# The odd half of a chunk's Toeplitz product: one 32-bit product of 128 columns, or three fp32r products of 128 columns

## The chip, the core and the metric

The program runs on one core of one Trainium2 chip. The metric is device time in microseconds (us) from start to end of one execution of the program. The engines are named as the profile names them: PE is TensorE's matmul, PEld its weight load (it overlaps PE), DVE is VectorE, ACT is ScalarE, POOL is GpSimd, SP is SyncE, which here only issues DMAs.

## The reference

`x` has the shape (B, H, T) = (128, 128, 2048), in float32. Two residual layers follow each other:

```python
W = weights[condition]                      # 16 matrices of 128 x 128, one picked per batch row
x = x + einsum('bct,bcd->bdt', x, W)        # layer 0
u_m = x * mask                              # mask: t < length[b]
K = 2 * Re(sum_n Cs[h,n] * exp(dtA[h,n] * t))      # one kernel of 2048 taps per channel h, N = 64 modes
y = causal_convolution(u_m, K) + u_m * D    # the reference does it with an FFT
x = x + y * mask                            # layer 1
```

Layer 1 is a causal convolution along time, with another kernel for each of the 128 channels.

## The kernel before

**Layer 0** multiplies one batch row at a time (a 128x128 matrix from `w_all`, with the identity already added, against 128x512 columns) and writes the result, `x1`, to a scratch in DRAM. Rows of the first half of time come first, in the set-up stretch; those of the second half are made in between the channels of layer 1.

**Layer 1** goes by channels. Time is cut into two segments of 1024 steps, each segment into 4 chunks of 256 steps (`CHUNK`, `NCH` = 4), each chunk into two blocks of 128 steps (`P`). For one channel and one segment the 128x1024 tile (batch by time) is loaded, turned by TensorE in 8 blocks (`turn`, L877 to L884), and kept as `u`, with time on the partitions. Output of a chunk is the sum of two products: the Toeplitz matrix of the first 256 taps on the chunk's own input (`from_chunk`), and a matrix of modes on the state that the chunks before left behind (`from_state`). States go from chunk to chunk through `drive` (all chunks' contribution at once) and `advance` (one 128x128 product after the other). The first segment's 128 channels run first, 124 of them with one row of layer 0 each (`row_in_parts`) and with the making of the matrices of a later channel (`make_mats`). The second segment's 128 channels have neither; they load what the first kept.

**Precision.** A 32-bit product is made in one of two ways. `mm` on 32-bit tiles is one call, which the trace shows as two weight loads and two matmuls. `split_mm` (L899 to L903) works on halves: each operand is held as a rounded part (`_hi`, type fp32r) and a remainder (`_lo`), and three calls make hi*hi, hi*lo and lo*hi; each such call is one weight load and one matmul. ScalarE makes the `_hi` tiles, VectorE subtracts to make the `_lo` tiles.

**A chunk in `from_chunk`.** The weights are a block of `u` (128 time steps by 128 batch rows), the moving operand is the Toeplitz matrix. The even block meets all 256 columns (L942, `split_mm`). The odd block is 128 steps later, so that it only reaches the second 128 columns of the output, by the first 128 columns of the same matrix (L943, `mm` on the 32-bit tiles `u_odd` and `toep`). Both accumulate in the same PSUM bank, where `from_state` adds the rest later.

**Order of the work.** Each engine runs its own list in program order and waits on counters. On TensorE a channel is: `drive`, then for each chunk c `advance(c)`, `from_chunk(c)`, `from_state(c - 1)`, with the turning of the next channel's tile and `make_mats` behind chunk 0 and the two halves of a row of layer 0 behind chunks 1 and 3. On ScalarE a channel is: state 1, the halves of the next row's operands, `keep_u` of the next channel's first bank, state 2, `keep_u` of its second bank, state 3, and the rest. `keep_u` (L604 to L608) reads a bank of four turned blocks and writes the two odd ones to `u_odd` (L607, 32 bits) and all four to `u_hi` (L608); `split_u` on VectorE then writes all four blocks of `u_lo`. `drive` waits until `u_lo` is complete (L917), and TensorE waits for the halves of the Toeplitz matrix ahead of chunk 0 (L959).

Of the kernel before, what the change touches and what calls it, by code (L numbers as in the profile page):

```python
# [28 lines left out]
B, H, T = 128, 128, 2048  # L29
P = 128  # L30
N = 64
NCOND = 16
CHUNK = 256
# [3 lines left out]
NBLK = SEG // P  # L37
# [31 lines left out]
def s4d_program(nc, x, cond, length, weights, log_dt, c_in, log_a_real, a_imag, d_in, const_in, out):  # L69
    fp32, fp32r, int32, uint8 = mybir.dt.float32, mybir.dt.float32r, mybir.dt.int32, mybir.dt.uint8  # L70
    ALU = mybir.AluOpType
    ACT = mybir.ActivationFunctionType
# [7 lines left out]
    with ctx:  # L80
        def sb(name, shape, dt=fp32):
            return ctx.enter_context(nc.sbuf_tensor(name, shape, dt))
# [13 lines left out]

        u_hi = [sb(f"u_hi{i}", [P, NBLK, B], fp32r) for i in range(2)]
        u_lo = [sb(f"u_lo{i}", [P, NBLK, B], fp32r) for i in range(2)]
        u_odd = [sb(f"u_odd{i}", [P, NBLK // 2, B]) for i in range(2)]
        w_all = sb("w_all", [P, NCOND, P])  # L100
        w_sel = [sb(f"w_sel{i}", [P, P]) for i in range(SLOTS)]
        const = sb("const", [P, NCONST])
# [27 lines left out]
        toep = [sb(f"toep{i}", [P, CHUNK]) for i in range(SLOTS)]  # L130
        t_hi = [sb(f"t_hi{i}", [P, CHUNK], fp32r) for i in range(SLOTS)]
        t_lo = [sb(f"t_lo{i}", [P, CHUNK], fp32r) for i in range(SLOTS)]
# [383 lines left out]
        def _(act):  # L516
# [87 lines left out]
            def keep_u(k, j, q):  # L604
                act.wait_ge(u_made, k * NQ + (q + 1))
                blocks = t_bank[q][:, :].rearrange("s (k b) -> s k b", b=B)
                nc.scalar.activation(u_odd[j % 2][:, 2 * q:2 * q + 2, :], blocks[:, 1::2, :], ACT.Copy)  # L607
                nc.scalar.activation(u_hi[j % 2][:, 4 * q:4 * q + 4, :], blocks, ACT.Copy).then_inc(u_half, 1)  # L608

            def keep_s(seg, k, j, c):  # L610
# [20 lines left out]
            for q in range(NQ):  # L631
                keep_u(0, 0, q)
# [5 lines left out]
            def channels(g, seg, with_rows):  # L638
                for j in range(SLOTS):
# [10 lines left out]
                    if after:  # L650
                        keep_u(k + 1, j1, 0)
                    keep_s(seg, k, j, 2)
                    if after:
                        keep_u(k + 1, j1, 1)
# [199 lines left out]
        def _(pe):  # L854
            mm = nc.tensor.matmul
# [43 lines left out]
            def split_mm(to, w_hi, w_lo, m_hi, m_lo, start, stop):  # L899

                mm(to, w_hi, m_hi, start=start, stop=False, skip_group_check=True)  # L901
                mm(to, w_hi, m_lo, start=False, stop=False, skip_group_check=True)  # L902
                return mm(to, w_lo, m_hi, start=False, stop=stop, skip_group_check=True)  # L903
# [33 lines left out]
            def chunk_columns(c):  # L937
                return y_bank[c // 2][:, (c % 2) * CHUNK:(c % 2 + 1) * CHUNK]

            def from_chunk(k, j, c):  # L940
                i, y = j % 2, chunk_columns(c)
                split_mm(y, u_hi[i][:, 2 * c, :], u_lo[i][:, 2 * c, :], t_hi[j][:, :], t_lo[j][:, :], start=(c % 2 == 0), stop=False)  # L942
                mm(y[:, P:CHUNK], u_odd[i][:, c, :], toep[j][:, 0:P], start=False, stop=True, skip_group_check=True)  # L943

            def from_state(seg, k, j, c):
                pe.wait_ge(s_split, splits_before(seg, k) + (c + seg))
# [4 lines left out]
            def channels(g, seg, with_rows):  # L951
                for j in range(SLOTS):
                    k = g * SLOTS + j
                    j1, j2 = (j + 1) % SLOTS, (j + 2) % SLOTS
                    after, then = later(g, j, seg, 1), later(g, j, seg, 2)
                    drive(seg, k, j)
                    if seg == 1:
                        pe.wait_ge(mats_ready, mats_before(1, k) + 2)
                    pe.wait_ge(toep_split, k + 1)  # L959
                    pe.wait_ge(e_split, k + 1)  # L960
                    for c in range(NCH):
                        if c >= 1 - seg and c < NCH - seg:
                            advance(seg, k, j, c)
                        if c % 2 == 0 and not (isinstance(k, int) and k == 0):
                            pe.wait_ge(y_taken, k * NQ + (c // 2 - 1))
                        from_chunk(k, j, c)
                        if c - 1 >= 1 - seg:
                            from_state(seg, k, j, c - 1)
                        if c == 0 and after:
                            pe.wait_ge(x1_loaded[j1], after[2] * 16 + 16)  # L970
                            for q in range(NQ):
                                turn(k + 1, j1, q)
                        if c == 0 and then and then[0] == 0:
                            make_mats(k + 2, j2)
                        if with_rows and c % 2:
                            row_in_parts(k, j, c // 2)
                    from_state(seg, k, j, NCH - 1)
# [46 lines left out]
```

## Time and profile before

| | |
|---|---|
| three runs | 2365.02 us median, 2339.96 to 2377.55 us |
| profiled execution | 2353.96 us, its span 2352.0 us, so 2.0 us lie around the span |
| granted TensorE clock, mean | 0.994 |
| busy share of the span | PE 93%, PEld 80%, DVE 86%, ACT 70%, POOL 56% |
| 16 DMA engines | 276 GB/s on average |

The profile is one execution. Busy time is the time in which at least one instruction of the engine is recorded. Matmuls overlap each other in these records (the next one starts before the last has ended), so the pace of TensorE is read from start to start. The start of a channel's product and the start of the same product one channel later give the time of a channel. A weight load has records of its own (PEld). In the list of waits, each row says who waited on whom, for how long in total, how many times, and the longest.

### The profile page before, as it was taken

The numbers are of one execution on the slowest core, as the hardware profiler recorded it, in microseconds if no ns is written. First come the engines' busy times: TensorE is split into PE (matmuls) and PEld (weight loads), VectorE is DVE, ScalarE is ACT, GpSimd is POOL, SyncE is SP. The second block draws the span as 40 slices with busy tenths as digits, with TensorE's granted clock in tenths as the row PEclk, the third lists the DMA queues.
The fourth block names the chain that finished last, engine by engine and source line by source line (L and its number), as shares of the span: only waits on it lengthen the run. The fifth ranks groups of instructions, "written<-read, shape, count | busy, mean of one in ns | idle before, by whom it ended". The sixth has DMA issues, their size and how long they took to land.

```text
span 2352.0 us, 61812 instructions
## 1 busy us (share of the span) xinstructions
PE 2197.0 (93%) x15101; PEld 1892.2 (80%) x15101; DVE 2016.7 (86%) x4125; ACT 1646.6 (70%) x4865; POOL 1321.2 (56%) x1864
## 2 busy tenths in 40 slices
PE   6766677999999999999999999999999999999999
PEld 2222223888888888888888888889999999999999
DVE  4999201999999999999999999989999999999997
ACT  4545545777777777777777777767767677776776
POOL 0994501777777777777777777634343343434332
PEclk9999999999999999999999999999999999999999
DMA  8999899888888888888898888767777777777776
GB/s 325 410 349 353 304 360 360 277 289 297 283 293 295 295 289 296 290 292 293 290 301 291 293 283 298 267 210 223 217 221 219 221 222 218 222 219 221 220 221 193
DMA packets 278052, 648.07 MB, mean 276 GB/s; under 512 B 31362, under 2 KB 146308, under 8 KB 278020
## 3 DMA queue, kind: packets, MB, share of 16 engines
q1 hardware_dynamic: 259012, 578.49, 76.0%
q10 hardware_dynamic: 19008, 69.21, 7.3%
q8 instruction: 13, 0.21, 0.0%
q14 instruction: 19, 0.16, 0.0%
HBM read 328.82 MB, written 318.77 MB: 275 GB/s over the span
## 4 chain that ended last, share of the span: by engine, by line
PE 38%; POOL 31%; issue 18%; ACTq 5%; DMA 3%; ACT 3%; POOLq 1%; DVE 1%; SPq 1%; DVEq 0%
POOL x_lo L495 14%; PE bank L901 7%; PE bank L902 7%; PE bank L903 7%; POOL outer L470 6%; PE bank L870 6%; PE bank L943 5%; POOL e_mat L475 4%; POOL e_rev L477 4%; PE bank L935 4%; ACTq L527 4%; PE bank L883 3%; POOL w_lo L492 2%; POOL par L467 2%; ACT w_sel L528 1%
## 5 line engine op out<-in xcount | busy, mean ns | idle before, releaser
L795 DVE TENSOR_TENSOR u_lo<-bank,u_hi 128x512 fp32r<-128x512 f32 x512 | 349.5, 683 | 78.0 <-ACT u_hi L608 74.2
L467 POOL COPY par<-table 128x72 f32 (+1 forms) x256 | 102.2, 399 | 541.0 <-PE bank L903 475.5
L495 POOL TENSOR_TENSOR x_lo<-row_x,x_hi 128x256 fp32r<-128x256 f32 x496 | 398.0, 833 | 0.0
L943 PE MATMUL bank<-toep,u_odd 128*128 128x128 f32 x2048 | 394.8, 274 | 0.0
L552 ACT ACTIVATE row_y<-bank 128x512 f32<-128x512 f32 x512 | 303.9, 594 | 115.0 <-PE bank L870 114.5
L870 PE MATMUL bank<-row_x,w_sel 128*128 128x512 f32 x528 | 271.7, 640 | 119.3 <-ACT w_sel L528 91.1
L807 DVE COPY_PREDICATED decay<-mask,bank 128x512 f32<-128x512 uint8 x512 | 375.9, 734 | 0.7 <-PE bank L903 0.6
L617 ACT ACTIVATE state<-bank 128x128 f32<-128x128 f32 x768 | 214.6, 279 | 220.6 <-PE bank L935 122.3
L901 PE MATMUL bank<-t_hi,u_hi 128*128 128x256 f32 x1024 | 354.4, 346 | 7.5 <-DVE decay L807 7.5
L870 PEld LDWEIGHTS bank<-row_x,w_sel 128*128 128x128 f32 x528 | 93.3, 196 | 295.1 <-issue 153.4
L470 POOL TENSOR_TENSOR outer<-par 128x256 f32<-128x256 f32 x512 | 317.3, 641 | 20.5
L943 PEld LDWEIGHTS bank<-toep,u_odd 128*128 128x128 f32 x2048 | 315.7, 190 | 0.0
L901 PE MATMUL bank<-e_hi,s_hi 128*128 128x256 f32 x896 | 307.9, 344 | 4.2 <-DVE s_lo L801 3.0
L608 ACT ACTIVATE u_hi<-bank 128x512 fp32r<-128x512 f32 x512 | 302.3, 590 | 0.0
L801 DVE TENSOR_TENSOR s_lo<-state,s_hi 128x128 fp32r<-128x128 f32 x768 | 260.8, 340 | 43.8 <-ACT s_hi L620 42.9
L903 PE MATMUL bank<-t_hi,u_lo 128*128 128x256 f32 x1024 | 288.1, 281 | 0.0
L902 PE MATMUL bank<-t_lo,u_hi 128*128 128x256 f32 x1024 | 287.3, 281 | 0.0
L935 PE MATMUL bank<-state,r_mat 128*128 128x128 f32 x1280 | 273.1, 295 | 3.5 <-ACT state L617 0.8
L620 ACT ACTIVATE s_hi<-state 128x128 fp32r<-128x128 f32 x768 | 238.6, 311 | 24.3
L902 PE MATMUL bank<-e_lo,s_hi 128*128 128x256 f32 x896 | 252.9, 282 | 0.0
L903 PE MATMUL bank<-e_hi,s_lo 128*128 128x256 f32 x896 | 252.3, 282 | 0.0
L883 PE MATMUL bank<-eye_r,tile_r 128*128 128x128 f32 x2048 | 225.8, 253 | 10.4 <-DMA decay<-x_scratch 9.7
(146 smaller groups left out, 5930.5 us busy)
## 6 DMA issues: line engine op xcount, KB each, us to landing
row_x<-in_x SPq DMA_DIRECT2D x256, 512.0 KB, 6.5
decay<-x_scratch SPq DMA_DIRECT2D x256, 512.0 KB, 5.6
out<-decay SPq DMA_DIRECT2D x256, 512.0 KB, 3.5
x_scratch<-row_y ACTq DMA_DIRECT2D x132, 512.0 KB, 6.2
x_scratch<-row_y SPq DMA_DIRECT2D x124, 512.0 KB, 3.7
toep<-k_scratch SPq DMA_DIRECT2D x256, 128.0 KB, 4.9
k_scratch<-k_pad SPq DMA_DIRECT2D x128, 192.0 KB, 4.8
b_scratch<-b_whole SPq DMA_DIRECT2D x128, 128.0 KB, 3.4
```

The source lines that it names most:

```text
L470: pool.tensor_tensor(outer[:, n, :].rearrange("p (a b) -> p a b", b=LOW), par[j][:, p0:p0 + LOW].unsqueeze(2).to_broadcast([P, LOW, LOW]), ...
L495: last = pool.tensor_tensor(x_lo[i][:, cols], row_x[j][:, cols], x_hi[i][:, cols].bitcast(fp32), ALU.subtract)
L552: nc.scalar.activation(row_y[j][:, q * BANK:(q + 1) * BANK], from_bank[:, :], ACT.Copy).then_inc(row_taken, 1)
L608: nc.scalar.activation(u_hi[j % 2][:, 4 * q:4 * q + 4, :], blocks, ACT.Copy).then_inc(u_half, 1)
L795: v.tensor_tensor(u_lo[j % 2][:, blocks, :], t_bank[q][:, :].rearrange("s (k b) -> s k b", b=B), u_hi[j % 2][:, blocks, :].bitcast(fp32), ...
L807: v.copy_predicated(tile[j][:, cols], mask[:, seg * SEG + q * BANK:seg * SEG + (q + 1) * BANK], y_bank[q][:, :]).then_inc(y_taken, 1)
L870: mm(to_bank[:, :], w_sel[j][:, :], row_x[j][:, q * BANK:(q + 1) * BANK], start=True, stop=True).then_inc(row_made, 1)
L901: mm(to, w_hi, m_hi, start=start, stop=False, skip_group_check=True)
L902: mm(to, w_hi, m_lo, start=False, stop=False, skip_group_check=True)
L903: return mm(to, w_lo, m_hi, start=False, stop=stop, skip_group_check=True)
L935: mm(s_bank[j % 2][:, c * P:(c + 1) * P], r_mat[j][:, :], whole[:, :], start=False, stop=True, skip_group_check=True).then_inc(s_made, 1)
L943: mm(y[:, P:CHUNK], u_odd[i][:, c, :], toep[j][:, 0:P], start=False, stop=True, skip_group_check=True)
```

## The change

The odd block's product is made from the halves that exist already: `u_hi`, `u_lo` of the odd block as weights, the first 128 columns of `t_hi`, `t_lo` as the moving operand, in three calls. `u_odd` and the ScalarE copy that fills it are gone. Nothing else is edited; no wait is added, removed or moved.

```diff
-        u_odd = [sb(f"u_odd{i}", [P, NBLK // 2, B]) for i in range(2)]
...
             def keep_u(k, j, q):
                 act.wait_ge(u_made, k * NQ + (q + 1))
                 blocks = t_bank[q][:, :].rearrange("s (k b) -> s k b", b=B)
-                nc.scalar.activation(u_odd[j % 2][:, 2 * q:2 * q + 2, :], blocks[:, 1::2, :], ACT.Copy)
                 nc.scalar.activation(u_hi[j % 2][:, 4 * q:4 * q + 4, :], blocks, ACT.Copy).then_inc(u_half, 1)
...
             def from_chunk(k, j, c):
                 i, y = j % 2, chunk_columns(c)
                 split_mm(y, u_hi[i][:, 2 * c, :], u_lo[i][:, 2 * c, :], t_hi[j][:, :], t_lo[j][:, :], start=(c % 2 == 0), stop=False)
-                mm(y[:, P:CHUNK], u_odd[i][:, c, :], toep[j][:, 0:P], start=False, stop=True, skip_group_check=True)
+                split_mm(y[:, P:CHUNK], u_hi[i][:, 2 * c + 1, :], u_lo[i][:, 2 * c + 1, :], t_hi[j][:, 0:P], t_lo[j][:, 0:P], start=False, stop=True)
```

## Rows read from the trace of the kernel before

**Rows 1.** The page's granted TensorE clock in 40 slices of the span.
```profile
PEclk9999999999999999999999999999999999999999
```

**Rows 2.** By stage: window, us, busy PE, PEld, DVE, ACT, POOL (instructions), clock, DMA.
```profile
400.00:1480.00 1080.00, 1059.45 (x7441) 942.77 (x7442) 1005.23 (x2037) 840.29 (x2524) 797.14 (x1195) 1.00 0.87 292
...
1545.00:2340.00 795.00, 791.46 (x6591) 788.10 (x6590) 727.76 (x1643) 558.50 (x1773) 306.80 (x500) 1.00 0.74 220
```

**Rows 3.** The same view of the odd product's line L943 alone: PE, PEld.
```profile
400.00:1480.00 1080.00, 184.94 (x960) 147.74 (x960) 1.00 0.87 292
1545.00:2340.00 795.00, 195.29 (x1013) 156.26 (x1012) 1.00 0.74 220
```

**Rows 4.** Waits of PEld, first segment (400 to 1480): who, on whom, us, times, longest.
```profile
PEld bank L935 <- ACT state L617: 33.2, 83, 0.6
PEld bank L901 <- DVE s_lo L801: 13.7, 50, 0.6
PEld bank L901 <- DVE t_lo L790: 9.9, 11, 1.5
```

**Rows 5.** All waits of PE, then of PEld, in the second segment (1545 to 2340).
```profile
PE bank L883 <- DMA decay<-x_scratch: 3.2, 4, 1.7
...
PEld bank L883 <- issue: 5.2, 9, 1.9
```

**Rows 6.** Timeline of PE, second segment: start us, duration us, engine, line, operation.
```profile
2002.94 0.28 PE L902 MATMUL bank<-t_lo,u_hi 128*128 128x256 f32 x1
2003.06 0.28 PE L903 MATMUL bank<-t_hi,u_lo 128*128 128x256 f32 x1
2003.18 0.39 PE L943 MATMUL bank<-toep,u_odd 128*128 128x128 f32 x2
2003.32 0.36 PE L901 MATMUL bank<-e_hi,s_hi 128*128 128x256 f32 x1
```

**Rows 7.** Timeline of PEld in the same stretch.
```profile
2002.94 0.19 PEld L903 LDWEIGHTS bank<-t_hi,u_lo 128*128 128x128 f32 x1
2003.06 0.31 PEld L943 LDWEIGHTS bank<-toep,u_odd 128*128 128x128 f32 x2
2003.29 0.19 PEld L901 LDWEIGHTS bank<-e_hi,s_hi 128*128 128x128 f32 x1
```

**Rows 8.** Timeline around a late load in the first segment, PE and PEld.
```profile
906.91 0.39 PE L901 MATMUL bank<-e_hi,s_hi 128*128 128x256 f32 x1
907.13 0.28 PE L902 MATMUL bank<-e_lo,s_hi 128*128 128x256 f32 x1
...
906.91 0.19 PEld L901 LDWEIGHTS bank<-e_hi,s_hi 128*128 128x128 f32 x1 [0.24 <-DVE s_lo L801]
```

**Rows 9.** Timeline of 32-bit products of 512 columns in the set-up stretch.
```profile
210.15 1.98 PE L870 MATMUL bank<-row_x,w_sel 128*128 128x512 f32 x4 [0.45 <-ACT w_sel L528]
...
210.68 0.19 PEld L870 LDWEIGHTS bank<-row_x,w_sel 128*128 128x128 f32 x1 [0.24 <-ACT row_y L552]
211.11 0.19 PEld L870 LDWEIGHTS bank<-row_x,w_sel 128*128 128x128 f32 x1 [0.24 <-issue]
```

**Rows 10.** Timeline of PEld: the eight transposes of a channel.
```profile
2000.61 0.77 PEld L883 LDWEIGHTS bank<-eye_r,tile_r 128*128 128x128 f32 x8
```

**Rows 11.** Groups of weight loads by line, whole span: count, busy us, mean ns.
```profile
L943 PEld LDWEIGHTS bank<-toep,u_odd 128*128 128x128 f32 x2048 | 315.7, 190 | 0.0
...
L883 PEld LDWEIGHTS bank<-eye_r,tile_r 128*128 128x128 f32 x2048 | 195.0, 141 | 17.8 <-issue 15.1 <-DMA decay<-x_scratch 0.4
L903 PEld LDWEIGHTS bank<-t_hi,u_lo 128*128 128x128 f32 x1024 | 192.4, 188 | 0.0
```

**Rows 12.** Timeline of ACT in one channel of the first segment.
```profile
903.45 0.36 ACT L607 ACTIVATE u_odd<-bank 128x256 f32<-128x256 f32 x1
903.72 0.59 ACT L608 ACTIVATE u_hi<-bank 128x512 fp32r<-128x512 f32 x1
904.19 0.28 ACT L617 ACTIVATE state<-bank 128x128 f32<-128x128 f32 x1
```

## The prediction

> **What bounds the kernel now.** I first read the clock: it is at nine tenths or more in each of the 40 slices [rows 1], so nothing in the two channel stages comes from a slow TensorE. Then I read the busy time by stage. In the second segment PE is busy 791 of 795 us, in the first 1059 of 1080 [rows 2]. Records of matmuls overlap, so a high share alone proves little; I look for what PE waits for. In the second segment all waits of PE and PEld together are 8.4 us [rows 5]: TensorE sets the time there. In the first segment the weight loads wait 33.2 us for ScalarE's state and 13.7 us for VectorE's `s_lo` [rows 4]; TensorE is the bound there with some slack that others cause. VectorE is next: 1005 of 1080 us [rows 2].
>
> The time of a channel follows from the odd product's own count, 8 matmuls per channel (4 chunks, two passes each): 960 matmuls are 120 channels, so 1080 / 120 = 9.00 us in the first segment; 1013 are 126.6 channels, so 795 / 126.6 = 6.28 us in the second [rows 3].
>
> **What an odd product costs now.** Its first pass starts at 2003.18 [rows 6]. The product behind it, L901, waited for its load, so I take its true start from its successor: L902 starts at 2003.52, less the 0.12 that a 256-column call takes (2003.06 to 2003.18), gives 2003.40. The odd product holds TensorE for 0.22 us, two passes of 0.11.
>
> Two limits could make a pass 0.11, and the forecast hangs on which one holds for the new calls. One is columns: 32-bit passes of 512 columns go at (211.11 - 210.68) = 0.43 us [rows 9], which is 0.107 for 128 columns; fp32r calls are twice as fast, 0.12 for 256 columns, 0.06 for 128. The other is the weight load. L943's two loads are recorded as one row of 0.31 with 0.19 each [rows 7], so the second starts 0.12 after the first, at 2003.18, where the first pass starts; the load behind them starts at 2003.29, 0.11 later. A load thus starts only when the product before it has started: one load ahead, never two. How long a product must wait for its load when nothing else holds it is seen at a late one: at 906.91 both the load and its product L901 stand, after 0.24 us of idle time; the product's record is 0.39 instead of the usual 0.28, and the next starts as if it had begun at 907.01 to 907.02 [rows 8]. So a load takes about 0.11 us before its product can run, whatever the number of columns. The loads of the halves are the same length as those of the 32-bit blocks, 188 ns against 190 [rows 11].
>
> **The change, part by part.** *The odd product.* Three calls of 128 columns stream 0.06 us each, but each brings a load of 0.11 us that can't be hidden behind 0.06. I take 0.11 us per call: 0.33 instead of 0.22, so +0.11 us per chunk and +0.44 us per channel. The trace has no fp32r product of 128 columns that is not a transpose, so I bound the call from both sides: not under the load's 0.105 (the rows' last digit), not above the 0.12 of a call with twice the columns. That is 0.315 to 0.36 per chunk, +0.38 to +0.56 us per channel. I take 0.11, as that is what L943's loads show in the same place. Loads that go faster, and calls that are no faster than 32-bit ones, are rivals below.
>
> *Waits.* None is added. The halves of the Toeplitz matrix are already awaited ahead of chunk 0, `u_lo` ahead of `drive`, and the even product just before uses both.
>
> *The ScalarE copy.* Two copies a channel go. Each delays what is behind it by 0.27 us (903.45 to 903.72 from start to start) [rows 12], so `u_hi` of a bank comes 0.27 earlier, the state behind it too, and the second bank and state 0.54. In the second segment nobody on the path waits for that: ScalarE is busy 559 of 795 us there [rows 2], and no wait of PE or PEld names it [rows 5]. It is worth nothing. In the first segment it removes what TensorE waits for, while TensorE itself reaches `advance(2)` 0.22 us later and `advance(3)` 0.33 later than now. The longest wait for a state is 0.6 [rows 4], so with both moves I take all 33.2 us as gone, and half of the 13.7 us for `s_lo`, since that stands on VectorE behind its own full list: 40 us together. Bounds: nothing, or all 46.9.
>
> *The freed tile.* `u_odd` was read by nobody else; no DMA touches it. Nothing.
>
> **The sum.** Second segment: 128 x 0.44 = 56, less half of the 8.4 us of waits that a slower TensorE would hide: +52 us (bounds 49 - 8 = 41, and 72). First segment: 128 x 0.44 = 56, less 40: +16 us (bounds 49 - 47 = 2, and 72). Set-up and end have no odd products but the last channel's. Together +68 us on the profiled execution's own 2354 us (span 2352 and 2 around it): 2422. The runs' median lies 11 us above that execution, which is less than their spread of 38; I round up to 2425. The bounds give 2397 and 2498, the likeliest case's own range.
>
> **The rivals.** Written for a call of s us, the sum is 2354 + 1024 x (3s - 0.22) - 44. With 2% (47 us, about what a measurement of this kernel can tell from no change), it is slower from s = 0.103 on and faster below s = 0.073. My 0.11 lies near the first, so part of my own case, where more waits vanish than I took, falls within 2%.
>
> *Rival 1: loads at the transposes' pace; no change.* The eight transposes have fp32r tiles of 128 columns, and their loads take 0.77 in all with 0.14 for one [rows 10], (0.77 - 0.14) / 7 = 0.09 from start to start. With s = 0.09: 3 x 0.09 = 0.27, +0.05 per chunk, 51 us, less 44: 2361. Against it: a transpose's load is recorded at 141 ns, that of a half of `u` at 188 [rows 11]; it is another kind of load. The Trainium skill would put the pace lower still: "TensorE: Matmul & The Clock Gate", section "Back-to-back issue gap", gives about 81 ns per product in a sustained stream of load and product at 128 columns. By that the sum would be an estimated 2334. The rows here show 0.11 for a load with its product outside the transposes [rows 7, 8], so I don't follow it. Chance 0.12.
>
> *Rival 2: columns alone; faster.* If loads could run two ahead of their products, a call would take its 0.06: 3 x 0.06 = 0.18, -0.04 per chunk, -41 us, and with 44 us of waits gone 2269; VectorE, at 727.76 / 126.6 = 5.75 us per channel of the second segment [rows 2, 3], would still fit under the 6.12 left. It decides from s = 0.073 down. Against it: the load behind L943's second pass starts only as that pass does [rows 7], and a load by itself keeps its product for 0.11 [rows 8]. Chance 0.06.
>
> *Rival 3: narrow fp32r calls are not fast; much slower.* The change would then not do what it says: each call would cost like the 32-bit product of its size, 0.22 us. 3 x 0.22 = 0.66, +0.44 per chunk, 451 us in all, less some 50 of waits: 2755. For it: no fp32r product in the trace is narrower than 256 columns but the transposes, so full pace at 128 is not shown. Against it: the transposes, narrow and on fp32r tiles, have one load each, 2048 for 256 channels of eight [rows 11], and run at 0.09. Chance 0.12.
>
> **How the numbers follow.** My case has 0.70: 0.58 slower by over 2%, and 0.12 within 2%, where the first segment gives back all its waits and the call costs 0.105. With the rivals: faster 0.06; within 2% 0.12 + 0.12 = 0.24; slower 0.58 + 0.12 = 0.70. The range leaves out rival 3 and rival 2, 0.18: from 2350, just under rival 1's 2361, to 2498, the end of my own case.
>
> **What the profile would show.** L943's rows are gone, and L901, L902 and L903 each have 1024 products of 128x128 with `u_hi` or `u_lo`, one load each; PE has 1024 more instructions. The three starts lie 0.11 apart, and from the first to the true start of the next product is 0.33. A channel of the second segment takes 6.28 + 0.42 = about 6.70 us, one of the first about 9.1. ScalarE's L607 group (two rows a channel) is gone, and the loads' waits on `state` with it. I am wrong if the narrow calls start 0.09 or 0.06 apart (rivals 1, 2), if they have two loads or 0.22 from start to start (rival 3), or if the first segment's channel grows by the full 0.44 although the waits on `state` are gone: then another wait has come in their place, and VectorE's `s_lo` would be the first to look at.

## The result, and the profile after

| | before | changed |
|---|---|---|
| median of 4 runs each | 2363.93 us (2339.96 to 2377.55) | 2397.99 us (2391.96 to 2408.62) |
| profiled execution, its span | 2353.96, 2352.0 us | 2391.96, 2390.0 us |
| PE instructions | 15101 | 16125 |

The ratio of the runs is 1.0179, with a 95% interval from 1.0133 to 1.0225: slower, by 34 us in the medians and 38 us between the two profiled executions. The interval leaves out 1, so it is slower; but it reaches across the 2% that was named as what a measurement can tell, so on which side of that it lies is open.

Where the 38 us are is read from an instruction that runs once per channel. ScalarE copies the last state of a channel to `edge` in the first segment, and halves that edge in the second. The view of tile `edge` gives the first and the last start of each, 127 channels apart. First the kernel before, then the changed one (duration in ns as min/median/max, then first and last start in us).

```profile
L617 ACT ACTIVATE edge<-bank x128: 259/280/288, 414.2 to 1545.1; 128x128 f32<-128x128 f32 x128
L625 ACT ACTIVATE s_hi<-edge x128: 310/312/315, 1545.8 to 2342.6; 128x128 fp32r<-128x128 f32 x128
```

```profile
L615 ACT ACTIVATE edge<-bank x128: 254/278/288, 409.6 to 1532.5; 128x128 f32<-128x128 f32 x128
L623 ACT ACTIVATE s_hi<-edge x128: 311/312/313, 1533.7 to 2380.1; 128x128 fp32r<-128x128 f32 x128
```

The second segment went from 796.8 to 846.4 us (6.27 to 6.66 us per channel): +49.6 us. The first went from 1130.9 to 1122.9 us (8.90 to 8.84): -8.0 us. The set-up stretch was 4.6 us shorter in this execution. That is chance: in the runs below whose set-up stretch is the changed kernel's, the first `edge` comes anywhere from 405.8 to 424.7. So the whole loss, and more, is in the second segment.

There TensorE's timeline shows why. One chunk of the changed kernel (start us, duration us), PE and then PEld:

```profile
2004.55 0.28 PE L901 MATMUL bank<-t_hi,u_lo 128*128 128x256 f32 x1
2004.67 0.23 PE L899 MATMUL bank<-t_hi,u_hi 128*128 128x128 f32 x1
2004.73 0.27 PE L900 MATMUL bank<-t_lo,u_hi 128*128 128x128 f32 x1
2004.84 0.28 PE L901 MATMUL bank<-t_hi,u_lo 128*128 128x128 f32 x1
2004.95 0.33 PE L899 MATMUL bank<-e_hi,s_hi 128*128 128x256 f32 x1
2005.12 0.28 PE L900 MATMUL bank<-e_lo,s_hi 128*128 128x256 f32 x1
```

```profile
2004.55 0.19 PEld L899 LDWEIGHTS bank<-t_hi,u_hi 128*128 128x128 f32 x1
2004.67 0.19 PEld L900 LDWEIGHTS bank<-t_lo,u_hi 128*128 128x128 f32 x1
2004.78 0.19 PEld L901 LDWEIGHTS bank<-t_hi,u_lo 128*128 128x128 f32 x1
2004.89 0.19 PEld L899 LDWEIGHTS bank<-e_hi,s_hi 128*128 128x128 f32 x1
2005.00 0.19 PEld L900 LDWEIGHTS bank<-e_lo,s_hi 128*128 128x128 f32 x1
```

The first narrow call's load starts at 2004.55, as the call before it does, and its product starts 0.12 later, at 2004.67. From there the loads follow each other every 0.11 us (2004.67, 2004.78, 2004.89, 2005.00). The second narrow call is recorded 0.06 us after the first, the time of the first call's columns, but has to wait for its load. The odd product starts at 2004.67; the product behind it truly starts 0.12 before its successor's 2005.12, at 2005.00. That is 0.33 us, where the 32-bit product took 0.22 [rows 6, 7].

In the first segment the wait list of the weight loads (400 to 1480: us, times, longest) is nearly empty. This is the whole of it, 11.5 us, where [rows 4] had 33.2 us on the state, 13.7 on `s_lo` and 9.9 on `t_lo`. [rows 4] shows three of seven rows; the seven come to 76.1 us. PE's own list, which went from 18.9 to 4.8 us, comes on top.

```profile
PEld bank L899 <- DVE t_lo L788: 4.0, 3, 1.7
PEld bank L881 <- issue: 3.8, 10, 0.6
PEld bank L899 <- issue: 3.1, 7, 0.6
PEld bank L899 <- DVE decay L805: 0.6, 2, 0.3
```

In the second segment the waits of PE and PEld go from the 8.4 us of [rows 5] to 5.8 (1534 to 2380). All of these lie in its first 26 us; from 1560 to 2375 there is not one wait: TensorE runs through.

### The profile page after: what moved, and what is told of

Same layout as the page of the kernel before. It is cut to its first block, busy times and chain, and to the rows that moved or that the text cites. A ratio compares the mean times of both kernels' runs of the same rounds, so it can differ in the third digit from the quotient of the medians.

```text
span 2390.0 us, 63348 instructions
## 1 busy us (share of the span) xinstructions
PE 2248.1 (94%) x16125; PEld 1999.2 (84%) x16125; DVE 2038.5 (85%) x4125; ACT 1550.2 (65%) x4353; POOL 1288.8 (54%) x1864
## 4 chain that ended last, share of the span: by engine, by line
PE 48%; POOL 26%; issue 14%; ACTq 4%; DMA 3%; ACT 3%; POOLq 1%; DVE 1%; SPq 0%; DVEq 0%
POOL x_lo L494 12%; PE bank L901 11%; PE bank L900 11%; PE bank L899 11%; PE bank L868 6%; POOL outer L469 5%; PE bank L933 4%; PE bank L881 4%; ACTq L526 3%; POOL e_mat L474 3%; POOL e_rev L476 3%; POOL w_lo L491 2%; ACT w_sel L527 1%; ACT row_y L551 1%; POOL par L466 1%
## 5 line engine op out<-in xcount | busy, mean ns | idle before, releaser
L899 PE MATMUL bank<-t_hi,u_hi 128*128 128x256 f32 (+1 forms) x2048 | 586.3, 286 | 4.0 <-DVE decay L805 3.7
L901 PE MATMUL bank<-t_hi,u_lo 128*128 128x256 f32 (+1 forms) x2048 | 571.2, 279 | 0.0
L900 PE MATMUL bank<-t_lo,u_hi 128*128 128x256 f32 (+1 forms) x2048 | 569.2, 278 | 0.0
L799 DVE TENSOR_TENSOR s_lo<-state,s_hi 128x128 fp32r<-128x128 f32 x768 | 307.2, 400 | 114.5 <-ACT s_hi L618 104.6
L899 PEld LDWEIGHTS bank<-t_hi,u_hi 128*128 128x128 f32 x2048 | 388.6, 190 | 14.2 <-DVE t_lo L788 5.3
L466 POOL COPY par<-table 128x72 f32 (+1 forms) x256 | 65.8, 257 | 613.5 <-PE bank L901 552.6
L900 PEld LDWEIGHTS bank<-t_lo,u_hi 128*128 128x128 f32 x2048 | 391.9, 191 | 5.1
L901 PEld LDWEIGHTS bank<-t_hi,u_lo 128*128 128x128 f32 x2048 | 389.0, 190 | 0.0
L899 PE MATMUL bank<-e_hi,s_hi 128*128 128x256 f32 x896 | 284.4, 317 | 0.0
L933 PE MATMUL bank<-state,r_mat 128*128 128x128 f32 x1280 | 255.9, 281 | 0.0
```

Source lines behind the costliest of these rows:

```text
L799: v.tensor_tensor(s_lo[c][:, :], whole[:, :], s_hi[c][:, :].bitcast(fp32), ALU.subtract).then_inc(s_split, 1)
L933: mm(s_bank[j % 2][:, c * P:(c + 1) * P], r_mat[j][:, :], whole[:, :], start=False, stop=True, skip_group_check=True).then_inc(s_made, 1)
```

## The experiments

Times per channel come from the same two ACT rows as above, (last start - first start) / 127. "Ratio" is against the kernel before, in runs on the same chip. Each time of a segment is from one trace. How far such times repeat can be seen where the narrow calls are the same or nearly so: with three calls of 128 or 64 columns the second segment took 846.4, 843.5 and 847.1 us in three kernels, the first 1122.9 and 1126.2 in the two of them that make no copy. A difference of 3 to 4 us says nothing, then, and one of 9 us is not far above that.

### Does a narrow call cost its load or its columns?

The three odd products over 64 columns, and over 256:

```diff
-split_mm(y[:, P:CHUNK],  u_hi[...], u_lo[...], t_hi[j][:, 0:P],  t_lo[j][:, 0:P],  ...)
+split_mm(y[:, P:P + 64], u_hi[...], u_lo[...], t_hi[j][:, 0:64], t_lo[j][:, 0:64], ...)    # 64 columns
+split_mm(y,              u_hi[...], u_lo[...], t_hi[j][:, :],    t_lo[j][:, :],    ...)    # 256 columns
```

> The changed kernel with the three odd products over 64 columns instead of 128 (the other 64 columns of the odd half are left out). Theory A, a call costs its weight load: starts still 0.11 us apart, a channel of the second segment stays at 6.64 us within 0.05, total within 15 us of the changed kernel. Rival C, a narrow call costs columns at some slower rate (0.11 us for 128 columns): 0.055 us less per call, 0.66 us less per channel, 5.98 us, total about 150 us less.

> The changed kernel with the three odd products over all 256 columns of the chunk (what they add to the even half doesn't belong there). Theory A, a call costs the longer of its weight load and its columns: a call of 256 columns is 0.118 us against the load's 0.11, so a channel of the second segment goes from 6.64 to 6.66 to 6.75 us, twice the columns for nearly nothing. Rival C, narrow calls cost by columns: 0.11 us more per call, 1.3 us more per channel, near 8 us.

With 64 columns the second segment, by the view of `edge`, takes

```profile
L623 ACT ACTIVATE s_hi<-edge x128: 311/312/313, 1552.1 to 2399.2; 128x128 fp32r<-128x128 f32 x128
```

847.1 us, 6.67 us per channel: what it takes with 128 columns (6.66). In the timeline of PEld one chunk looks as before, with the three narrow calls' loads at 0.13, 0.10 and 0.11 from each other and from the next:

```profile
2004.31 0.19 PEld L899 LDWEIGHTS bank<-t_hi,u_hi 128*128 128x128 f32 x1
2004.44 0.19 PEld L900 LDWEIGHTS bank<-t_lo,u_hi 128*128 128x128 f32 x1
2004.54 0.19 PEld L901 LDWEIGHTS bank<-t_hi,u_lo 128*128 128x128 f32 x1
2004.65 0.19 PEld L899 LDWEIGHTS bank<-e_hi,s_hi 128*128 128x128 f32 x1
```

With 256 columns the second segment takes

```profile
L623 ACT ACTIVATE s_hi<-edge x128: 311/312/313, 1579.3 to 2437.4; 128x128 fp32r<-128x128 f32 x128
```

858.1 us, 6.76 per channel, 0.01 over what I expected. Four times the columns cost 0.09 us per channel, 12 calls, under 0.01 us a call. Theory A holds: an fp32r call of 64 or 128 columns costs its weight load, 0.11 us, and at 256 columns the columns' own 0.12 has drawn level. A fixed cost of 0.11 us for any call would look the same in these two runs; against it stand the transposes of 128 columns, which go at 0.09 each with their shorter loads [rows 10, 11]. No run kept the narrow products and left out their loads. The total with 256 columns, 2449.27 us in one run, and its first segment, 1159.5 us, can't be set beside the others: on that chip the kernel before takes 2411.41 us. The total with 64 columns was 2411.05 us in its one run, 19 over the changed kernel's profiled execution and outside the 15 that I expected; it lies ahead of and outside the second segment, the first ran 1126.2 us against 1122.9 and the set-up was 15 us longer (its first `edge` at 424.7 instead of 409.6).

### What was the copy worth?

The changed kernel with the copy back (nobody reads it), and the kernel before without it:

```diff
 # copy back, in the changed kernel
+nc.scalar.activation(u_odd[j % 2][:, 2 * q:2 * q + 2, :], blocks[:, 1::2, :], ACT.Copy)
 # no copy, in the kernel before
-nc.scalar.activation(u_odd[j % 2][:, 2 * q:2 * q + 2, :], blocks[:, 1::2, :], ACT.Copy)
-mm(y[:, P:CHUNK], u_odd[i][:, c, :], toep[j][:, 0:P], start=False, stop=True, skip_group_check=True)
+mm(y[:, P:CHUNK], u_hi[i][:, 2 * c + 1, :].bitcast(fp32), toep[j][:, 0:P], start=False, stop=True, skip_group_check=True)
```

> The changed kernel with ScalarE's 32-bit copy of u's odd blocks put back (written, read by nobody). Theory A, the copy's place on ScalarE is what cost the first segment its waits: TensorE's loads wait for the state again, a channel of the first segment goes from 8.89 to 9.05 to 9.25 us, the second segment stays at 6.64, total 20 to 40 us over the changed kernel. Rival B, the waits vanished only because TensorE itself got slower and reaches them later: the copy is free, first segment 8.9 us, total as the changed kernel within 10 us.

> The kernel before without the copy; its odd product stays one 32-bit product (two loads, two passes) but reads the rounded half of u as 32-bit weights, so that the remainder of u's odd blocks is left out of the result. Theory A: the copy's removal alone is a gain that the three products ate: a channel of the first segment falls from 9.00 to 8.4 to 8.6 us, one of the second from 6.28 to 6.2 to 6.28, total 50 to 75 us under the kernel before. Rival B (the copy is hidden): no change, within 10 us.

With the copy back: 2414.34 us, ratio 1.0213 (1.0171 to 1.0254). The view of `edge`, and below it the first rows of the loads' waits in the first segment:

```profile
L617 ACT ACTIVATE edge<-bank x128: 257/283/289, 418.8 to 1558.6; 128x128 f32<-128x128 f32 x128
L625 ACT ACTIVATE s_hi<-edge x128: 311/312/313, 1559.4 to 2402.9; 128x128 fp32r<-128x128 f32 x128
```

```profile
PEld bank L935 <- ACT state L617: 9.9, 39, 0.4
PEld bank L901 <- DVE t_lo L790: 8.2, 7, 1.9
...
PEld bank L901 <- DVE s_lo L801: 2.7, 12, 0.5
```

The first segment takes 1139.8 us (8.97 per channel), 16.9 more than without the copy, the second 843.5 (6.64). Neither theory had it whole. The copy is not free (B), but the waits on the state come back to 9.9 us only, not to 33.2, and those on `s_lo` to 2.7, not to 13.7. Most of them went with the copy in place, because TensorE comes later: the three products by themselves cost the first segment 1139.8 - 1130.9 = 8.9 us, and the second 843.5 - 796.8 = 46.7.

Without the copy and with the 32-bit product (which leaves out the remainder of `u`'s odd blocks): 2340.55 us, ratio 0.9926 (0.9882 to 0.9970).

```profile
L615 ACT ACTIVATE edge<-bank x128: 254/278/287, 405.8 to 1527.7; 128x128 f32<-128x128 f32 x128
L623 ACT ACTIVATE s_hi<-edge x128: 311/312/315, 1528.6 to 2323.7; 128x128 fp32r<-128x128 f32 x128
```

```profile
PEld bank L899 <- DVE t_lo L788: 21.8, 16, 2.1
PEld bank L899 <- DVE s_lo L799: 21.7, 65, 0.8
...
PEld bank L933 <- ACT state L615: 7.4, 28, 0.3
```

The first segment takes 1121.9 us (8.83), 9.0 less than before: a gain, but not the 50 to 75 us of theory A. The waits on the state are nearly gone (33.2 to 7.4), and waits on `t_lo` (9.9 to 21.8) and `s_lo` (13.7 to 21.7) have come instead. The state was the first thing late, not the thing that set the pace. That theory of mine fell here. Set beside the changed kernel, which has no copy either, this run also gives the price of the three products without the copy: 1122.9 - 1121.9 = 1.0 us in the first segment, 846.4 - 795.1 = 51.3 in the second.

### The copy moved to where ScalarE waits

```diff
 def keep_u(k, j, q):
-    nc.scalar.activation(u_odd[...], blocks[:, 1::2, :], ACT.Copy)
     nc.scalar.activation(u_hi[...], blocks, ACT.Copy).then_inc(u_half, 1)
...
+def keep_odd(k, j):                                  # at the end of the channel's list
+    for q in range(NQ):
+        act.wait_ge(u_ready, k * NQ + (q + 1))
...
+        nc.scalar.activation(u_odd[...], blocks[:, 1::2, :], ACT.Copy).then_inc(u_kept, 1)
...
+                        if c == 0:
+                            pe.wait_ge(u_kept, k * NQ + NQ)
                         from_chunk(k, j, c)
```

> The kernel before with the 32-bit copy kept but moved to the end of the channel's list on ScalarE, behind VectorE's read of the same bank, where ScalarE waits for TensorE anyway; the odd product stays 32-bit. Theory A: same gain as without the copy, first segment 8.4 to 8.6 us per channel, second 6.2 to 6.3, total 50 to 75 us under the kernel before. Rival B, the copy costs ScalarE's time wherever it stands, or chunk 0 now waits for it: first segment at 9.0 or above, total not under the kernel before.

2352.67 us, ratio 0.9944 (0.9906 to 0.9982): a little under both kernels, and within 2% of the kernel before: 11 us in the medians (2363.22 for the kernel before on that chip) where theory A had asked for 50 to 75. First segment 1128.7 us (8.89), second 793.2. TensorE's list of waits in the first segment now has a row that was not there:

```profile
PE bank L910 <- ACT u_odd L614: 15.7, 16, 1.9
```

So part of the gain went into a wait of chunk 0 for the moved copy. The largest row of the loads' waits there, 45.1 us, is put down to "issue", which names no cause. Of the versions that compute everything, this is the fastest that was run.

### What holds the first segment near 8.8 us?

With the copy gone the channel stays at 8.83 us, while TensorE waits. VectorE in turn waits there for `t_hi` (57.0 us, 400 to 1480), which waits for the load of the Toeplitz matrix (67.6 us, 420 to 1450). Seven kernels try to bring that load forward or to lighten VectorE. Three of them queue the load one store earlier, one writes the taps sooner, one makes VectorE's work less, and two at the end combine such edits with the moved copy:

```diff
 # Toeplitz load queued earlier, first segment
-                    if after and after[0] == 0:                       # start of the channel's list on SP
-                        load_toeplitz(0, k + 1, j1, after[2])
...
+                    if then and then[0] == 0:                         # ahead of the store of the output
+                        load_toeplitz(0, k + 2, j2, then[2])
                     store_x2(seg, k, j)
 # taps sooner: keep_k(k + 2, j2) in the middle of mats(k + 3), ahead of r_mat, not behind split_u
```

> The changed kernel with the first segment's Toeplitz loads queued one store earlier (channel k + 2's load ahead of the store of channel k's output, instead of k + 1's behind it). Theory D: in the first segment a ring of SP's queue, the Toeplitz load, its two halves, and VectorE's list up to the last masking, which lets SP go on, takes about 8.9 us per channel whatever TensorE does; this is where the 0.44 us of new products per channel went. With the ring broken, a channel of the first segment falls from 8.90 to TensorE's own 8.80 to 8.85 us and no wait on t_lo is left; total 5 to 12 us less than the changed kernel, too little to tell by the total. Rival E, the chain of ScalarE's x_hi, POOL's x_lo and par, and VectorE sets the 8.9: no change.

> The kernel before with the 32-bit copy moved to the end of the channel's list on ScalarE and the first segment's Toeplitz loads queued one store earlier; odd product 32-bit. Theory D: with both rings loosened a channel of the first segment falls from 8.95 to 8.5 to 8.7 us, total 35 to 65 us under the kernel before. Rival E (another chain sets 8.9): first segment at 8.9, total as with the moved copy alone, 10 us under the kernel before.

> The kernel before with only the first segment's Toeplitz loads queued one store earlier; copy where it was. Theory D: 8.97 to 8.75 to 8.9 us per channel of the first segment, as the copy still delays the states; total 8 to 27 us less. Rival E: no change.

All three were much slower: 2587.24 us for the changed kernel with the early load (ratio 1.0727, 1.0642 to 1.0812), 2542.89 for the moved copy (1.0565), 2550.06 for the kernel before (1.0583). The first segment went to 10.2 us per channel. SP's queue, which runs in order, now stands at the load until the taps' store has landed (this row is of the kernel before with the early load, 400 to 1480), and so TensorE waits for the next tile, whose load is queued behind:

```profile
SPq L341 <- DMA k_scratch<-k_pad: 352.5, 100, 4.6
```

```profile
PE bank L884 <- DMA decay<-x_scratch: 150.3, 93, 3.3
```

In the kernel before the same wait on the taps' store is 27.1 us. The 150.3 us, over some 105 channels, are 1.4 us for each, about what a channel lost. The edit did not loosen the chain, it put another wait into the queue, so it says nothing on theories D and E. Sooner taps alone, and a lighter VectorE:

> The kernel before without the copy (the odd product reads the rounded half as 32-bit weights, the remainder of u's odd blocks is left out), and VectorE writes the kernel's taps (k_pad) in the middle of the list that makes the matrices, about 2 us sooner in a channel of the first segment. Theory F: what holds a channel of the first segment at 8.9 us is a chain over two channels, k_pad on VectorE, its store, the Toeplitz load, t_hi, t_lo and VectorE's list back to k_pad. With k_pad 2 us sooner the chain allows 7.9, and VectorE's own list (8.3 us) or TensorE's (8.4) is next: 8.4 to 8.65 us per channel, t_lo's wait for t_hi (57 us without the edit) under 10 us. Rival G, VectorE's list alone sets 8.9: no change.

> The kernel before without the copy as in the run before, with k_pad in its old place, and VectorE's remainder of the mode matrix (e_lo) made over 32 of its 256 columns, in both segments (the other columns keep old values, so part of the remainder is wrong): VectorE has about 0.5 us less per channel. Theory F (the chain over two channels): the chain holds that instruction once in two channels, so a channel of the first segment falls by 0.2 to 0.3, to 8.6 to 8.7 us. Rival G (VectorE's list alone): it falls by the full 0.5, to 8.4. If neither counts: 8.9.

Sooner taps: one run of 2331.71 us; first segment 1111.0 us, 8.75 per channel. Lighter VectorE: one run of 2338.63 us; 1112.8 us, 8.76, for 0.23 us less work (`e_lo` went from 684 to 455 ns, not by the 0.5 us that I had put down). Against 8.83 both gain less than 0.1 us, and neither theory is met. The wait of `t_lo` for `t_hi` was to go under 10 us with sooner taps, and it did not move (400 to 1480):

```profile
DVE t_lo L790 <- ACT t_hi L627: 58.8, 60, 2.7
```

It was 57.0 us without the edit. But the edit did not bring the load forward either, as SP's waits show (420 to 1450):

```profile
SPq L356 <- ACT b_hi L586: 308.9, 117, 4.6
SPq L332 <- DVE k_pad L778: 0.9, 3, 0.5
```

In the run without the copy, which has the taps in their old place, these two are 168.1 and 144.2 us, together 312.3 against 309.8. SP no longer waits for the taps, and waits that much longer at the next entry of its queue: the store of `b_whole`, which needs ScalarE's `b_hi` and stands ahead of the Toeplitz load. So this run does not tell whether the load would come sooner if sooner taps reached it, and theory F is not settled by it. Two more, both with a 32-bit product and nothing left out:

> The kernel before with the 32-bit odd product and its copy, but the copy stands on ScalarE just ahead of the Toeplitz matrix's half, where ScalarE waits for the load, and k_pad is written in the middle of the matrices' list. Theory F: the first segment goes to 8.4 to 8.7 us per channel, the second stays at 6.21 to 6.25: 30 to 70 us under the kernel before, faster than both kernels. Rival G: 8.9, 10 to 20 us under the kernel before.

> The kernel before with its 32-bit odd product, the copy at the end of the channel's list on ScalarE, k_pad written in the middle of the matrices' list, and the first segment's Toeplitz loads queued one store earlier; nothing is left out. Theory H: two things hold the Toeplitz load of the first segment, its place behind the store of the previous output, which waits for VectorE's last masking, and the landing of the taps' store, which is late because k_pad is; each edit alone ran into the other. Together they free the load: t_lo's wait for t_hi goes under 10 us, a channel of the first segment from 8.95 to 8.4 to 8.7 us, the second segment stays at 6.21, total 30 to 65 us under the kernel before. Rival G, VectorE's list with its waits on other chains sets the pace: 8.8 to 8.95, 10 to 25 us under the kernel before.

The first: 2374.13 us, ratio 1.0051 (1.0005 to 1.0098). The first segment fell to 8.77, between what the two theories asked for, but the second rose to 6.55: the copy now stands ahead of `t_hi` there too, and VectorE waits for it (1600 to 2300):

```profile
DVE t_lo L800 <- ACT t_hi L635: 59.6, 107, 0.6
```

TensorE waits 44.6 us in that stretch, at the turning of the next tile (29.8 on "issue", 14.8 on the tile's load); in the kernel before it is 1.9. How the late `t_lo` leads to that wait was not followed up.

The second: 2490.64 us, ratio 1.0490 (1.0433 to 1.0547), first segment 9.97. Even with the taps written sooner, SP stood 350.2 us at their store. Theory H's two edits together did not free the load.

What holds a channel of the first segment near 8.8 us when TensorE doesn't is therefore open. The runs show that it is not the copy alone, not the taps' time alone and not VectorE's list alone; each moves it by less than 0.1 us. One ring that the rows show was never tested by itself: ScalarE makes `t_hi`, then `b_hi`; SP's store of `b_whole` waits for `b_hi`; the next Toeplitz load is queued behind that store; and the next `t_hi` waits for that load (61.9 us, 71 times, in the run with sooner taps). It is a candidate, not a finding; the early loads loosened it, but the wait on the taps' store hid whatever that gave. A load of the Toeplitz matrix on a queue of its own, past SP's order, was not tried.

## Why the prediction was right, and where it was off

**TensorE bounds the second segment: right.** It has no wait left past the first 26 us, and the channel grew by what the calls cost. Forecast +52 us, measured +49.6; of the channel about 6.70 us, measured 6.66.

**A call of 128 columns costs its load, 0.11 us: right.** Three starts and the next product's true start give 0.33 us, as forecast; the run with 64 columns shows that fewer columns make it no cheaper. Rivals 1 and 2 (0.09, 0.06) and rival 3 (0.22) are out: the loads are 0.11 apart, and each call has one load. The mean records of the narrow calls alone would have misled (226 to 276 ns, against 274 for a pass of the 32-bit one): the second and third are recorded from the moment they could have started, so their records hold the wait for the load. The starts of the loads show the pace.

```profile
L899 PE MATMUL bank<-t_hi,u_hi 128*128 128x128 f32 x1024 | 231.7, 226 | 0.0
L900 PE MATMUL bank<-t_lo,u_hi 128*128 128x128 f32 x1024 | 280.9, 274 | 0.0
L901 PE MATMUL bank<-t_hi,u_lo 128*128 128x128 f32 x1024 | 282.8, 276 | 0.0
```

On the figure of 81 ns per product that the Trainium skill gives ("TensorE: Matmul & The Clock Gate", section "Back-to-back issue gap"), the measurement decides: 110 ns here.

**The first segment gives 40 us back through the copy: wrong in the size and mostly in the cause.** I had +16 us there (bounds 2 and 72), and it was -8.0, outside my own bounds. The failed term is "all 33.2 us as gone, and half of the 13.7". It took two rows, 46.9 us, for all that could vanish; the loads' list held 76.1 us and PE's own 18.9 more, and in the changed kernel they are 11.5 and 4.8. The prediction does name TensorE's later arrival beside the copy, but lets it act on those two rows alone. The runs show that most of the waits went because of it: the three products, 46.7 to 51.3 us of new work in the second segment, cost the first 8.9 us with the copy in place and 1.0 without it. So for work of this size TensorE was not the bound there. The copy itself is worth 16.9 us beside the three products (1139.8 against 1122.9) and 9.0 beside the 32-bit one (1130.9 against 1121.9), each from single traces.

**The sum.** 2422 was worked out for the profiled execution and 2391.96 measured: 30 us too high, and below the 2397 where my own case ended. 24 of these are the first segment (16 + 8), 2 the second, and 4.6 the set-up stretch, which is chance. The forecast for the median, 2425, is 27 over the measured 2398. The range 2350 to 2498 holds it with room to spare, but that room had been left for rival 1, which did not come true. The forecast's sign is right, and the move is about half of the 61 us that 2425 was over the measured median before. Slower by over 2% had 0.70; the ratio came out at 1.8%, with an interval on both sides of 2%, at the border that I had named for this case, where more waits vanish than I took. The sign is right for the reason given, the price of the loads in the second segment; that the total landed near the border is the first segment's miss.

## What to carry to other kernels

Before a product of 32-bit tiles is split into three fp32r ones, count weight loads, not columns: at 64 and 128 columns each call costs its load (0.11 us here), so three narrow calls for two passes are a loss wherever TensorE is the bound. Wide calls should gain: an estimate from [rows 6, 9] for 256 columns is three calls of 0.12 us against two passes of 0.22; no run here tried it. Time that is added to an engine which already waits is paid first out of those waits, whoever causes them; take the whole wait list of that stage as the amount that can vanish, not the rows that the edit seems to touch. And the first thing that is late is not yet what sets the pace: when the copy that delayed the state was taken away, waits on `t_lo` and `s_lo` stood in its place.

## What the runs showed of the hardware that was not expected

A narrow product is recorded as started before its weights can be in: the second narrow call stands at 0.06 us behind the first, with a record of 0.27 us instead of 0.23, while the loads are 0.11 apart. With 64 columns it stands 0.03 behind (2004.43 and 2004.46), with 256 columns 0.12 (2004.52 and 2004.64): the record starts when the columns of the product before are through, not when the load is. And an fp32r call of 64 columns is no cheaper than one of 128: 6.67 us per channel against 6.66, with 12 such calls in it.
